# Four graph layers on eight cores: loads in the tiles' own layout, the adjacency transposed on TensorE, two hops in one product, one pass of moments a norm, and new orders of turns

**Profile.** The page is one execution under the profiler, slowest core; times in us unless marked ns, Lnnn a source line. Parts: engine busy times, 40 slices in busy tenths (PEclk is TensorE's granted clock), DMA queues, the critical chain, the costliest instruction groups (busy, mean ns, idle before and its releaser), DMA issues.

```text
span 123.8 us, 2650 instructions; the slowest of 8 cores (120.5 to 123.8 us)
## 1 busy us (share of the span) xinstructions
PE 114.5 (93%) x838; PEld 107.1 (87%) x838; DVE 91.9 (74%) x299; ACT 73.2 (59%) x197; POOL 51.2 (41%) x109
## 2 busy tenths in 40 slices
PE   7859999999999999999999999997986998989991
PEld 7758999999998998999999899985866998988990
DVE  0259877477889989589899889999997839976201
ACT  4144384488766797688677857658446036554430
POOL 5206994542224324210425523336683536242500
PEclk9995999999999999999999999999997569999999
DMA  3896000000000000000000000000000000101011
GB/s 73 185 290 222 5 5 0 0 3 0 0 8 0 3 0 0 5 0 0 0 8 0 0 0 0 5 0 0 0 0 5 5 0 9 33 0 48 0 42 42
DMA packets 3497, 3.09 MB, mean 25 GB/s; under 512 B 507, under 2 KB 3100, under 8 KB 3484
## 3 DMA queue, kind: packets, MB, share of 16 engines
q1 hardware_dynamic: 3484, 2.92, 8.7%
HBM read 2.40 MB, written 0.52 MB: 24 GB/s over the span
## 4 chain that ended last, share of the span: by engine, by line
PE 69%; issue 8%; DVE 7%; POOL 6%; DMA 4%; ACT 4%; SPq 0%; POOLq 0%; ACTq 0%; DVEq 0%
PE psum L744 14%; PE psum L757 9%; PE psum L762 7%; PE psum L763 7%; PE psum L751 6%; PE psum L767 6%; PE psum L737 6%; PE psum L905 6%; PE psum L777 4%; DMA adj_nat<-adj 4%; POOL rstd L345 2%; POOL y L360 2%; PE psum L949 2%; PE psum L842 1%; DVE state L491 1%
## 5 line engine op out<-in xcount | busy, mean ns | idle before, releaser
L367 POOL TENSOR_TENSOR state_lo<-state,state_hi 128x256 fp32r<-128x256 f32 x20 | 15.3, 766 | 30.4 <-ACT state_hi L649 30.3
L762 PE MATMUL psum<-m_hi,gate_hi 128*128 128x256 f32 x60 | 18.9, 318 | 0.7 <-ACT r_gate L662 0.6
L763 PE MATMUL psum<-m_hi,gate_lo 128*128 128x256 f32 x60 | 16.7, 280 | 0.0
L767 PE MATMUL psum<-m_lo,gate_hi 128*128 128x256 f32 x60 | 16.5, 287 | 0.0
L762 PEld LDWEIGHTS psum<-m_hi,gate_hi 128*128 128x128 f32 x60 | 11.3, 189 | 1.3 <-ACT r_gate L662 0.8
L905 PE MATMUL psum<-rh,gate_u 128*128 128x256 f32 x40 | 12.2, 387 | 0.0
L345 POOL TENSOR_TENSOR rstd<-var_eps,minus_half 128x2 f32<-128x2 f32 x16 | 11.5, 718 | 0.5
L657 ACT ACTIVATE m_hi<-psum 128x256 fp32r<-128x256 f32 x20 | 7.5, 382 | 6.9 <-PE psum L751 6.8
L763 PEld LDWEIGHTS psum<-m_hi,gate_lo 128*128 128x128 f32 x60 | 11.3, 189 | 0.1
L666 ACT ACTIVATE z_gate<-psum,gate_b 128x256 f32<-128x256 f32 x20 | 9.4, 472 | 3.0 <-PE psum L767 2.9
L473 DVE SCALAR_TENSOR_TENSOR rh<-r_gate,state 128x256 f32<-128x256 f32 x20 | 9.2, 461 | 2.6 <-ACT r_gate L662 2.5
(11 more groups left out here) (154 smaller groups left out, 345.1 us busy)
## 6 DMA issues: line engine op xcount, KB each, us to landing
x<-x SPq DMA_DIRECT2D x4, 128.0 KB, 6.3
gate_raw<-gates SPq DMA_DIRECT2D x1, 512.0 KB, 7.1
out<-x SPq DMA_DIRECT2D x4, 128.0 KB, 1.8
weight_raw<-weight SPq DMA_DIRECT2D x1, 448.0 KB, 5.8
theta_raw<-theta SPq DMA_DIRECT2D x1, 320.0 KB, 6.3
adj_nat<-adj SPq DMA_DIRECT2D x1, 256.0 KB, 4.6
adj_tr<-adj_t SPq DMA_DIRECT2D x1, 256.0 KB, 4.8
bias_rows<-bias SPq DMA_DIRECT2D x1, 33.0 KB
```

Source lines behind the costliest of these rows:

```text
L367: pool.tensor_tensor(state_lo[g], state[g], state_hi[g].bitcast(F32), ALU.subtract).then_inc(state_lo_set, 1)
L762: pe.matmul(out, gate_hi[:, which, :], v_hi, start=start, stop=False, skip_group_check=True)
L763: return pe.matmul(out, gate_lo[:, which, :], v_hi, start=False, stop=False, skip_group_check=True)
L767: return pe.matmul(out, gate_hi[:, which, :], v_lo, start=False, stop=False, skip_group_check=True)
```

**Old kernel.**

| what | value |
|---|---|
| median of 3 runs | 124.14 us (124.0 to 124.48) |
| span of the profiled execution, slowest of 8 cores | 123.8 us (120.5 to 123.8) |
| TensorE matmul busy | 114.5 us (93%), 838 matmuls |
| VectorE busy | 91.9 us (74%), 299 instructions |
| ScalarE busy | 73.2 us (59%) |
| GpSimd busy | 51.2 us (41%) |
| mean granted TensorE clock by core | 0.959 to 1.000 |
| table load of ScalarE | 1.28 us, at 0.73 us |
| chain that ended last, TensorE's share | 69% |
| DMA packets | 3497, under 512 B 507, under 2 KB 3100 |

**Computes.**

```python
h = maximum(layernorm(x), 0); x = x + L0(h)   # relu([h, A^T h, 2 A^T A^T h - h, same again] @ Theta1 + bias)
h = maximum(layernorm(x), 0); x = x + L1(h)   # 5 steps of a gated recurrence:
    # m = adj @ h (twice the same); z, r = sigmoid(m w3 + h u3), sigmoid(m w4 + h u3)
    # hv = tanh(m w5 + (r*h) u5); h = (1-z)*h + z*hv
h = maximum(layernorm(x), 0); x = x + L2(h)   # e = h a_i + (h a_j)^T, normed over the graph, * adj + adj,
                                              # leaky, softmax over axis 1, sigmoid(alpha @ h)
h = maximum(layernorm(x), 0); x = x + L3(h)   # [h, A h, A^2 h, A^3 h] (for two equal adjacencies) @ weight_1
```

**Change tried.** The host lays x, `adj` and the result out as the tiles stand in SBUF, so every partition has one contiguous piece. The transposed adjacency that the first layers need is made by TensorE from the natural one, in four transposes; the loaded one comes late in the queue and serves the scores alone. The adjacency and its square stand side by side in one tile, so that a hop's product has 512 columns and fills one bank (layer 0 for graphs 1 to 3, layer 3 for all). One `bn_stats` reads both halves of the features interleaved, so that its moments of even and odd elements are those of the two halves; `bn_aggr` falls away. The bias product contracts over 128 partitions, most of them zero, instead of 33. There are 8 warming matmuls instead of 11, the warming exponential of ScalarE moves from the first place to behind `state_hi:0.0`, and all four lists are in new orders with new banks.

```diff
-WAKES = 11
+WAKES = 8
 VECTOR = """
-    stats0:0 aggr0:0 adj_lo norm0:0 adj_t_lo bias_lo h0_lo:0 stats0:1 stats0:2 aggr0:1 aggr0:2 stats0:3 power0_lo
+    stats0:0 norm0:0 adj_lo h0_lo:0 stats0:1 adj_t_lo stats0:2 norm0:1 bias_lo stats0:3 power0_lo h0_lo:1 norm0:2
...
 SCALAR = """
-    warm adj_hi adj_t_hi bias_hi h0_hi:0 h0_turned:0 power0_hi hops0_a:0 h0_hi:1 h0_hi:2 power1_hi hops0_b:0
+    adj_hi h0_hi:0 adj_t_hi hops0_a bias_hi h0_turned:0 h0_hi:1 power0_hi h0_turned:1 hops0_b h0_hi:2 power1_hi
+    hops0:1 gate_hi h0_hi:3 h0_turned:2 h1_hi:0 h0_turned:3 hops0:2 state0:0 state_hi:0.0 warm m_hi:0.0 h1_hi:1
...
 TENSOR = """
-    wake@0 power0@1 turn0:0@2 power0_rest hop0_a:0@3 hop0_a_low:0 out0:0@4 power1@5 hop0_b:0@6 turn0:1@7 hop0_a:1@0
+    wake@0 turn_adj@2 turn0:0@6 hop0_a@7 hop0_a_low power0@0 power0_rest power1@5 turn0:1@6 out0:0@1 hop0_b@3
...
-                sp.dma_start(x0[0].rearrange("p (t f) -> p t f", t=NT), x_dram[0]).then_inc(x_landed[0], 16)
-                sp.dma_start(adj_nat[:], adj.rearrange("(t p) w -> p t w", p=P)).then_inc(adj_landed, 16)
-                sp.dma_start(adj_tr[:], adj_t.rearrange("(t p) w -> p t w", p=P)).then_inc(adj_t_landed, 16)
...
+                sp.dma_start(x0[0], x[:, 0]).then_inc(x_landed[0], 16)
+                for t in range(NT):
+                    sp.dma_start(adj_nat[:, t, :], adj[:, t * N:(t + 1) * N]).then_inc(adj_landed[t], 16)
+                sp.dma_start(x0[1], x[:, 1]).then_inc(x_landed[1], 16)
...
+                sp.dma_start(adj_tr.rearrange("p t n -> p (t n)"), adj_t).then_inc(adj_t_landed, 16)
                 sp.dma_start(weight3_raw[:], weight3).then_inc(weight3_landed, 16)
...
                     sp.wait_ge(result_set, at("result", g))
-                    sp.dma_start(out_dram[g], x3[g].rearrange("p (t f) -> p t f", t=NT)).then_inc(out_stored[g], 16)
+                    sp.dma_start(out[g], x3[g]).then_inc(out_stored[g], 16)
...
-        bias_rows, bias_pair = sb("bias_rows", [LOW + 1, N]), sb("bias_pair", [LOW + 1, N], F32R)
+        bias_rows, bias_pair = sb("bias_rows", [P, N]), sb("bias_pair", [P, N], F32R)
+                pool.memset(bias_rows[:], 0.0).then_inc(bias_zero, 1)
...
                         dve.wait_ge(*ready(g))
-                        for t in range(NT):
-                            last = dve.bn_stats(tiles(stats[layer][g], t, 6), tiles(source[g], t))
-                        last.then_inc(stats_set[layer], 1)
-                    return step
-
-                def aggr_of(layer):
-                    def step(g, k):
-                        dve.wait_ge(stats_set[layer], at(f"stats{layer}", g))
-                        for t in range(NT):
-                            last = dve.bn_aggr(tiles(mean_var[layer][g], t, 2), tiles(stats[layer][g], t, 6))
-                        last.then_inc(mean_var_set[layer], 1)
+                        dve.bn_stats(moments_of[layer][g], source[g].rearrange("p (t f) -> p f t", t=NT)).then_inc(stats_set[layer], 1)
...
+                def turn_adj(g, k):
+                    out = take("turn_adj", 0, 0, adj_t_lo_set, 1)
+                    pe.wait_ge(ident_set, 1)
+                    for t in range(NT):
+                        pe.wait_ge(adj_landed[t], 16)
+                        for r in range(NT):
+                            last = pe.transpose(out[:, r * N + t * P:r * N + (t + 1) * P], adj_nat[:, t, r * P:(r + 1) * P], ident[:])
+                    last.then_inc(adj_t_sum, 1)
...
+                def hop0(g, k):
+                    out = take("hop0", g, k, hops0_set, at("hops0", g))
+                    pe.wait_ge(adj_lo_set, NT)
+                    pe.wait_ge(power_lo_set[0], 1)
+                    pe.wait_ge(h0_hi_set, at("h0_hi", g))
+                    hop_high(out, h0_hi[g], both_hi, both_lo, True)
...
-                def hop3_b(g, k):
-                    out = take("hop3_b", g, k, hop_b_set, at("hop_b", g))[:, 0:N]
-                    pe.wait_ge(power_lo_set[1], 1)
+                def hop3_low(g, k):
                     pe.wait_ge(h3_lo_set, at("h3_lo", g))
-                    hop_high(out, h3_hi[g], adj2_tr_hi, adj2_tr_lo, True)
-                    hop_low(out, h3_lo[g], adj2_tr_hi).then_inc(hop3_b_sum, 1)
+                    hop_low(bank("hop3", g), h3_lo[g], both_tr_hi).then_inc(hop3_sum, 1)
```

More of the change, by code:

```diff
@@ L51 @@
[L51 to L55, removed]
@@ new lines @@
+    ht_lo:0.2 state:2.0 stats1:3 m_lo:1.1 m_lo:0.2 ht_lo:2.1 norm1:3 rh:0.2 rh:1.1 ht_lo:3.0 m_lo:2.1 kept:0.2
+    lift:0.2 state:0.2 kept:1.1 rh:2.1 lift:1.1 ht_lo:0.3 state:1.1 kept:2.1 m_lo:3.0 m_lo:0.3 lift:2.1 state:2.1
+    ht_lo:1.2 rh:0.3 rh:3.0 kept:3.0 ht_lo:2.2 m_lo:1.2 kept:0.3 lift:0.3 state:0.3 m_lo:2.2 lift:3.0 rh:1.2
+    state:3.0 ht_lo:0.4 rh:2.2 kept:1.2 lift:1.2 m_lo:0.4 state:1.2 ht_lo:3.1 kept:2.2 rh:0.4 lift:2.2 m_lo:3.1
+    state:2.2 ht_lo:1.3 kept:0.4 lift:0.4 state:0.4 ht_lo:2.3 rh:3.1 m_lo:1.3 x2:0 stats2:0 kept:3.1 m_lo:2.3
@@ new lines @@
+    lift:3.1 state:3.1 rh:1.3 rh:2.3 kept:1.3 ht_lo:3.2 lift:1.3 state:1.3 kept:2.3 lift:2.3 m_lo:3.2 state:2.3
+    spread:0 ht_lo:1.4 square:0 rh:3.2 variance:0 m_lo:1.4 ht_lo:2.4 shift:0 kept:3.2 scores_t0:0 lift:3.2
+    scores_t1:0 state:3.2 rh:1.4 leaky_t1:0 m_lo:2.4 top_t1:0 kept:1.4 ht_lo:3.3 lift:1.4 nbias_t1:0 state:1.4
+    rh:2.4 leaky_t0:0 x2:1 m_lo:3.3 stats2:1 top_t0:0 kept:2.4 lift:2.4 nbias_t0:0 state:2.4 inv_t1:0 rh:3.3
+    values_t1:0 inv_t0:0 x2:2 values_t0:0 stats2:2 kept:3.3 lift:3.3 state:3.3 x3:0 spread:1 square:1 ht_lo:3.4
@@ new lines @@
+    variance:1 stats3:0 power2_lo shift:1 m_lo:3.4 scores_t0:1 scores_t1:1 leaky_t0:1 rh:3.4 leaky_t1:1 spread:2
+    top_t0:1 square:2 nbias_t0:1 kept:3.4 lift:3.4 top_t1:1 state:3.4 variance:2 h3_lo:0 nbias_t1:1 inv_t0:1 x2:3
+    values_t0:1 stats2:3 inv_t1:1 shift:2 values_t1:1 scores_t0:2 leaky_t0:2 scores_t1:2 top_t0:2 x3:1 nbias_t0:2
+    stats3:1 leaky_t1:2 top_t1:2 result:0 nbias_t1:2 inv_t0:2 spread:3 square:3 values_t0:2 inv_t1:2 variance:3
+    values_t1:2 h3_lo:1 shift:3 scores_t0:3 scores_t1:3 leaky_t0:3 x3:2 top_t0:3 stats3:2 leaky_t1:3 nbias_t0:3
@@ new lines @@
+    hops0:3 r_gate:0.0 state0:1 state_hi:1.0 z_gate:0.0 cand:0.0 h1_hi:2 m_hi:1.0 state0:2 state_hi:0.1 ht_hi:0.1
+    r_gate:1.0 state_hi:2.0 m_hi:2.0 m_hi:0.1 z_gate:1.0 cand:1.0 r_gate:0.1 r_gate:2.0 z_gate:0.1 cand:0.1
+    z_gate:2.0 ht_hi:1.1 cand:2.0 state_hi:1.1 ht_hi:0.2 state_hi:0.2 m_hi:1.1 m_hi:0.2 ht_hi:2.1 state_hi:2.1
+    r_gate:0.2 r_gate:1.1 h1_hi:3 m_hi:2.1 z_gate:0.2 cand:0.2 state0:3 z_gate:1.1 r_gate:2.1 state_hi:3.0 cand:1.1
+    ht_hi:0.3 state_hi:0.3 z_gate:2.1 m_hi:3.0 cand:2.1 m_hi:0.3 ht_hi:1.2 state_hi:1.2 r_gate:3.0 r_gate:0.3
@@ new lines @@
+    state_hi:2.2 z_gate:3.0 ht_hi:2.2 m_hi:1.2 z_gate:0.3 cand:0.3 cand:3.0 m_hi:2.2 r_gate:1.2 state_hi:0.4
+    ht_hi:0.4 r_gate:2.2 z_gate:1.2 cand:1.2 m_hi:0.4 state_hi:3.1 ht_hi:3.1 z_gate:2.2 r_gate:0.4 cand:2.2 m_hi:3.1
+    ht_hi:1.3 z_gate:0.4 cand:0.4 r_gate:3.1 ht_hi:2.3 state_hi:1.3 m_hi:1.3 state_hi:2.3 z_gate:3.1 m_hi:2.3
+    cand:3.1 r_gate:1.3 r_gate:2.3 state_hi:3.2 z_gate:1.3 ht_hi:3.2 cand:1.3 z_gate:2.3 h2:0 cand:2.3 m_hi:3.2
+    ht_hi:1.4 state_hi:1.4 r_gate:3.2 m_hi:1.4 ht_hi:2.4 z_gate:3.2 cand:3.2 state_hi:2.4 r_gate:1.4 m_hi:2.4
@@ new lines @@
+    z_gate:1.4 state_hi:3.3 ht_hi:3.3 cand:1.4 r_gate:2.4 m_hi:3.3 z_gate:2.4 weights_t1:0 cand:2.4 r_gate:3.3
+    weights_t0:0 z_gate:3.3 power2_hi cand:3.3 h2:1 tanh:0 state_hi:3.4 ht_hi:3.4 m_hi:3.4 h2:2 r_gate:3.4 h3_hi:0
+    z_gate:3.4 cand:3.4 weights_t0:1 h3_turned:0 weights_t1:1 hops3:0 hop_c:0 tanh:1 h2:3 weights_t0:2 weights_t1:2
+    h3_hi:1 tanh:2 h3_turned:1 hops3:1 hop_c:1 weights_t0:3 weights_t1:3 h3_hi:2 tanh:3 h3_turned:2 hops3:2 hop_c:2
+    h3_hi:3 h3_turned:3 hops3:3 hop_c:3
@@ L103 @@
[L103 to L107, removed]
@@ L108 @@
-    hop3_c:0@5 attend_t1:1 hop3_a_low:0 hop3_b:0@4 out3_a:0 turn2:3@6 out3_b:0 out3_c:0 column:3@0 row:3@5 var:3@1
-    attend_t0:2@3 turn3:1@7 attend_t1:2 hop3_a:1@4 hop3_b:1@6 out3:1@2 hop3_c:1@0 hop3_a_low:1 out3_b:1 out3_a:1
-    attend_t0:3@1 out3_c:1 attend_t1:3 turn3:2@7 hop3_a:2@3 hop3_b:2@5 hop3_c:2@6 hop3_a_low:2 out3:2@4 out3_b:2
-    out3_a:2 out3_c:2 turn3:3@0 hop3_a:3@2 hop3_b:3@1 out3:3@7 hop3_a_low:3 hop3_c:3@5 out3_b:3 out3_a:3 out3_c:3
+    wake@0 turn_adj@2 turn0:0@6 hop0_a@7 hop0_a_low power0@0 power0_rest power1@5 turn0:1@6 out0:0@1 hop0_b@3
@@ new lines @@
+    hop0:1@2 hop0_low:1 out0_hops:0 out0:1@4 out0_hops:1 turn0:2@0 hop0:2@5 turn0:3@7 hop0_low:2 hop0:3@2 turn1:0@1
+    adj:0.0@4 adj_low:0.0 out0:2@7 hop0_low:3 out0_hops:2 u3:0.0@1 w4:0.0 w4_low:0.0 turn1:1@2 adj:1.0@6 w5:0.0@3
+    w34:0.0 u5:0.0 adj_low:1.0 out0:3@4 turn1:2@2 u3:1.0@1 adj:2.0@7 turn:0.1@3 w4:1.0 w4_low:1.0 w5:1.0@5
+    adj_low:2.0 adj:0.1@0 adj_low:0.1 w34:1.0 u5:1.0 u3:0.1@2 w4:0.1 w4_low:0.1 u3:2.0@7 w4:2.0 w4_low:2.0 w34:0.1
```

(99 more changed lines are left out.)

154 lines of the change are left out of this document (53 added, 101 removed).

**Forecast.** TensorE was taken to bound the kernel wherever it is fed, with time to win at the head and around 92 to 100 us. Sum: 124.1 - 1.3 - 0.4 - 0.6 - 0.5 = 121.3 us, range 118.3 to 124.2.

**Effect.** Change in run time: -5.7%.

The changed kernel took 117.44 us (116.87 to 119.29, 4 runs) beside 124.31 us before: a ratio of 0.943, 95% interval 0.938 to 0.948. One run of each kernel was disturbed (119.29 and 135.01 us); the ratio leaves them out.

What follows compares the result with a forecast made beforehand.

Steps and rivals of the forecast that it cites:

- New orders can win little in the middle: Between 25 and 85 us, TensorE is busy 59.09 of 60 us, so new orders of turns gain little; no term.
- The adjacency: At the head, 384 KB instead of 640 KB ahead of the first products gains about 1.0 us, transposes mostly hidden.
- The recovery of the clock at the head: Granted clock, 0.60 from 8 to 12 us, recovers a little sooner or falls less: 0.3 us.
- The hops: 84 products of 256 columns become 42 of 512, guessed 0.01 us saved for each dropped: 0.4 us.
- The norms: Last layer's chain and refill near 92 us: one statistics pass, no aggregation or its hand-over, saves 0.6 us.
- The falls of the clock near 95 us: If the gap near 92 us shrinks, less time at clock 0.50: 0.5 us on average over cores.
- The strongest way to the other side: New order starves TensorE, clock halves, table load falls mid-ScalarE work: about 125.5 us; slower by over 0.5%, chance 0.11.

**Why the direction was right and the size was wrong.**

The kernel became 6.9 us faster (124.31 to 117.44 us, ratio 0.943 with 0.938 to 0.948); the forecast was 2.8 us. There is no single cause. By runs that kept or undid one part each, the gain is about 2.6 us from the new orders of turns, 2.0 us from the loads (what the queue has ahead of the first products, the adjacency in two halves, its transpose made on TensorE), and 1.8 us from one pass of moments a norm. The merged hops and the new layout gave nothing measurable. These sum to 6.4 us. The remaining 0.5 us (number of warming matmuls, bias over 128 partitions, the parts helping one another) was not separated, and each part's figure is uncertain by 0.8 to 1.0 us.

**"New orders can win little in the middle": this step failed.** The argument was that TensorE was busy 59.09 of 60 us from 25 to 85 us. With all the other parts put back and only the new orders kept, the kernel took 0.979 of the time before (0.973 to 0.986), 2.6 us less, and the stretch between the first and the last product of the recurrence went from 66.4 to 65.0 us. About 0.3 us of this are 768 columns of products that now stand outside the stretch (an estimate, at 0.12 us for 256), the rest is time won. The busy share was no bound: matmuls overlap in the profile, so a row of busy time covers short waits. TensorE's named waits in that stretch added up to 1.5 us before and 0.6 us with the new orders. Before, a transpose stood directly behind the candidate's product and began up to 0.91 us after it, released by ScalarE's gate; elsewhere the next product began after 0.24 us. No term of the sum held any of this. That these waits are what the orders won is read from the traces; no run took one turn's place back alone.

**The adjacency, forecast to come 1.0 us sooner: this step had the wrong path.** It had been argued that the whole adjacency would land sooner, since 384 KB instead of 640 KB stand ahead of the first products, and that the transposes would hide. It did not: by the medians over the cores it had landed at 5.4 us before and after. What changed is that its first half landed at 4.1 us and was worked on at once, and that nothing waits any more for the transposed copy, which landed at 6.6 us before. So the first product with the adjacency began at 6.4 us instead of 7.4 us. That this is the forecast 1.0 us is luck. With the old loads back and ScalarE's table load kept first, the kernel took 0.959 of the time before and not 0.943, 2.0 us more, all of it before the recurrence: the first product with the adjacency began at 7.2 us, and TensorE's waits were 2.3 us instead of 0.9 us. The larger pieces have no part in it: the changed kernel with the old layout alone took 0.937 (0.933 to 0.942).

**The recovery of the clock at the head, forecast 0.3 us: right direction, its size not separated.** Before, the granted clock fell to 0.50 between 7 and 13 us on five of eight cores. These reached the recurrence at 22.1 to 22.4 us, the three others at 21.3 to 21.7 us. In the changed kernel it fell on no core, though two ran at half pace at first (below); these reached it at 19.9 and 20.1 us, the others at 18.4 to 20.2 us. With the old loads back all eight cores had 12 to 24 products of 256 columns at half pace, 0.21 us apart and not 0.12 us. At 0.09 us each the median of 17 is 1.5 us of TensorE's time (an estimate), so much of the 2.0 us may have gone that way. But it need not have: with the old loads, the new orders and 11 warming matmuls instead of 8, six of eight cores had no such product and still reached the recurrence only at 21.0 to 21.8 us (that kernel has two passes of moments and hops of 256 columns besides). No run changed the number of warming matmuls alone.

**The hops, forecast 0.4 us: about nothing.** The guess was 0.01 us for each matmul dropped. Measured, one hop of six products with 512 columns took 1.47 us and one of twelve with 256 took 1.50 us, which is 5 ns a matmul dropped and 0.2 us in all; the kernel with hops of 256 took 0.944, the changed kernel's ratio. The Trainium skill, "TensorE: Matmul & The Clock Gate", section "Wait — 56ns, not 53.3ns?", puts the fixed cost of a matmul at full clock at about 2.5 ns beside its columns. The saving measured here is larger, 5 ns, read from a whole hop in steps of 10 ns, and half of what was guessed.

**The norms, forecast 0.6 us: right mechanism, too small.** With two passes and the aggregation back, the kernel took 0.958 (0.953 to 0.963), 1.8 us more than the changed one. On every core the stretch of the recurrence was about 0.4 us longer and the tail behind it 0.8 us longer, and on the slowest core, where the clock fell, the tail was 1.1 us longer still. The reading is that in that tail several norms stand on the refilling of TensorE, so a hand-over of VectorE delays it although VectorE is idle a quarter of the span; the saving in the recurrence was in no term.

**The falls of the clock near 95 us, forecast 0.5 us: too small, and what ended them is open.** The metric is the slowest core, and before, that core spent 95 to 100 us at clock 0.50 and took 32.2 us from the recurrence's last product on, against 29.8 us on the cores without a fall. The forecast averaged over the cores where a maximum was called for. The clock fell in the tail on five of eight cores before and with the new orders alone, on one with the two passes back, on none in the changed kernel, so it took several parts to end the falls. TensorE's idle time goes before them: in its least busy 3 us behind the recurrence or close to its end it worked 1.9 us before, on all eight cores, and 2.3 to 2.4 us in the changed kernel. The Trainium skill, "TensorE: Matmul & The Clock Gate", section "HAM oscillation — how this bites in real kernels", says that pauses of TensorE bring the half clock. The falls seen here agree, but a pause made one likely and not certain: three cores before had the same 1.9 us and did not fall, and 2.3 us went with five falls under the new orders alone and with one under the two passes.

**The strongest way to the other side, 125.5 us, did not come about.** Its table load in the middle of ScalarE's work did not happen: moving the warming exponential left the load at 0.73 us, ahead of the first wait. The same load did come late, at 5.22 us, in the run with the old loads in which ScalarE's list also began with the split of the adjacency, so the order of turns alone does not settle where it comes. And TensorE was not starved anew: no core's mean clock was under 0.999 in the profiled execution, or under 0.997 in the other runs.

**What to carry to other kernels.**

A busy share near 100% on a pipelined engine does not rule out gains from order: compare the distance from start to start with the best distance of the same pair elsewhere in the trace, and add up the excess. Count the columns between two marks before calling a shorter stretch a gain, as a new order also moves work across them. Where the metric is the slowest core, price a risk that hits some cores (here a fallen clock) at its full size and not at its mean. An engine with slack is still worth shortening where its result feeds a starving one; merging matmuls without dropping columns was not, here.

**What was not expected of the hardware.**

The granted clock read 1.00 from 8 to 12 us in the changed kernel, yet successive products of 256 columns there started 0.21 us apart, and 0.12 us apart only from 9.6 us on. The timeline of its slowest core:

```profile
7.08 0.41 PE L740 MATMUL psum<-both_hi,h_hi 128*128 128x256 f32 x1
7.29 0.41 PE L740 MATMUL psum<-both_lo,h_hi 128*128 128x256 f32 x1
7.50 0.63 PE L747 MATMUL psum<-both_hi,h_lo 128*128 128x256 f32 x2
7.93 1.05 PE L773 MATMUL psum<-both_hi,both_tr_hi 128*128 128x256 f32 x4
8.78 0.95 PE L773 MATMUL psum<-both_lo,both_tr_hi 128*128 128x256 f32 x4
9.57 0.64 PE L773 MATMUL psum<-both_hi,both_tr_lo 128*128 128x256 f32 x4
10.05 0.64 PE L773 MATMUL psum<-both_tr_hi,both_hi 128*128 128x256 f32 x4
```

0.21 us against 0.12 us is nearly the ratio of the two levels of the clock, so before its first recorded change the column is not to be trusted; the distances are. Two of the changed kernel's eight cores ran so, until 9.6 and 10.1 us. In the run with the orders alone, which has 11 warming matmuls and not 8, the same hop ran 0.12 us apart from 7.43 us on (core 0), and six of eight cores had no such product 0.21 us apart. Whether 11 would make the changed kernel faster still was not tried.
